# A convolution with weights mixed per sample: taps ordered by output half, the middle tap row mixed by VectorE and ScalarE, row additions by DMA, outer rows rescaled by ScalarE

## Chip, cores and metric

One core of one Trainium2 chip. The metric is the device time of one launch in microseconds, of the single core, for all 16 samples.

## What is computed

```python
def _gn(v, G=32, eps=1e-5):            # normalise over groups of 8 channels
    g = v.reshape(B_, G, C_ // G, H_, W_)
    m, s = jnp.mean(g, axis=(2, 3, 4), keepdims=True), jnp.var(g, axis=(2, 3, 4), keepdims=True)
    return ((g - m) / jnp.sqrt(s + eps)).reshape(v.shape)

pooled = jnp.mean(_gn(x), axis=(2, 3))
att = jax.nn.sigmoid(pooled @ att_w.T + att_b)            # (16, 4)
agg_w = jnp.einsum('nk,kocij->nocij', att, weight)        # 3x3 weights of its own for each sample
out = x + conv3x3(_gn(x), agg_w)                          # padding 1
```

x is (16, 256, 56, 56) and weight (4, 256, 256, 3, 3), all float32.

## The kernel before

**Work of a sample.** The convolution is done in a transformed form along the height: blocks of M = 4 output rows are computed from NC = 6 points. For each point j the input rows are combined into V (operations `v_single`, `v_pair` on VectorE) and the three vertical taps into U (`u_pair`). Both are kept as the sum of a high and a low float16 part: ScalarE makes the high part (`v_high`, `u_high`), VectorE the rest (`v_low`, `u_low`). TensorE multiplies them (`group`): one group is one point of one half of the image (chunk 0 upper, chunk 1 lower) and one half o of the output channels. It has 18 matmuls: two halves c of the input channels, three horizontal taps, and three products of high and low parts. Groups are named (k, o), where k is 0 to 5 in chunk 0 and 6 to 11 in chunk 1, so a sample has 24.

**Back from the points to rows.** The results of points go through four banks and one spare of PSUM. ScalarE copies groups 0 and 1 of a chunk into the temporaries TA and TB (`take_first`), and groups 2 and 3 into the two inner rows of the result in X (`take_pair`). VectorE adds groups 2 and 3 onto TA and TB (`take_other`), adds TA and TB onto the inner rows (`add_rows`, two operations of half a chunk row each, line 780), and forms the two outer rows from groups 4 and 5 and TA, TB (`take_edge`). A group with k of 4 or 5 can only start when `take_other` of the group two before it has read its bank.

**Weights.** At the start the four weight sets are in SBUF. For each sample TensorE mixes them with the attention values (`mix_tile`): nine tiles of 512 columns, the four 32-row bands side by side. In the first samples the weights are float32; two tiles per sample are then split into two float16 parts (`w_aside_too`, `w_high`, `w_low`), and a split tile takes 12 matmuls. ScalarE copies each mixed tile from PSUM to G (`take_taps`), from which `u_pair` reads.

**Statistics.** ScalarE sums x and its squares piece by piece (`sums`, `squares`; a piece is chunk and channel half), VectorE forms the group statistics in some 25 small steps, GpSimd sums the logits over partitions (`weigh`), ScalarE normalises (`norm`).

**Around a sample.** X holds two samples. GpSimd adds the input onto the finished rows by an accumulating DMA (`add_input`, line 1382, 784 KB, four per sample: chunk, half). SyncE stores the sum (`store`, line 402) and then loads the sample after next into the same place (`load`, line 399), which waits for the store:

```python
for o in range(CT):
    sp.wait_ge(x_added[chunk][o], n * 16 + 16)
    store(n, b, chunk, o)
if more:
    for c in range(CT):
        sp.wait_ge(stored[chunk][c], n * 16 + 16)
        load(n + 2, b, chunk, c)
```

**Order.** Each engine works through a list of calls written out by hand, one for the first sample and one (`epoch`) for the later ones. Semaphores count what each engine has done; tables such as `TAKES_DVE` give the count at which an item is reached. An engine that waits holds up everything behind it in its list, and the same is true of the DMA lists of SyncE and GpSimd. The sample n + 1 is begun inside the epoch of n.

Of the kernel before, what the change touches and what calls it, by code (L numbers as in the profile page):

```python
# [6 lines left out]
P = 128  # L7
# [18 lines left out]
WG = CT * KS * TAPS  # L26
# [9 lines left out]
ATT_SCALE = 2048.0  # L36
W_TOP = 2.0 ** 14
# [30 lines left out]
]  # L71
E_LATER = [
# [3 lines left out]
]  # L76
E_ORDER = (E_FIRST, E_LATER)
V_LO_FIRST = [
    (0, 4), (0, 3), (0, 1), (0, 2), (0, 0), (0, 5), (1, 2), (1, 1), (1, 3), (1, 4), (1, 0), (1, 5)
]  # L80
V_LO_SECOND = [
    (0, 1), (0, 3), (0, 2), (0, 4), (0, 5), (0, 0), (1, 1), (1, 2), (1, 3), (1, 5), (1, 4), (1, 0)
]
V_LO_LATER = [
    (0, 2), (0, 1), (0, 3), (0, 4), (0, 5), (0, 0), (1, 1), (1, 2), (1, 3), (1, 5), (1, 4), (1, 0)
]
V_LO = (V_LO_FIRST, V_LO_SECOND, V_LO_LATER)
U_LO_FIRST = [
    (1, 1), (0, 1), (0, 2), (1, 2), (1, 3), (0, 5), (1, 5), (0, 3), (1, 4), (0, 0), (0, 4), (1, 0)
]  # L90
U_LO_SECOND = [
    (0, 1), (0, 2), (1, 1), (1, 2), (1, 3), (0, 3), (1, 4), (1, 0), (0, 0), (0, 4), (1, 5), (0, 5)
]
U_LO_LATER = [
    (0, 1), (0, 2), (1, 1), (1, 3), (1, 2), (0, 3), (1, 4), (1, 0), (0, 0), (0, 4), (1, 5), (0, 5)
]
U_LO = (U_LO_FIRST, U_LO_SECOND, U_LO_LATER)
V_HI_FIRST = [
    (0, 4), (0, 3), (0, 1), (0, 2), (0, 0), (0, 5), (1, 1), (1, 2), (1, 3), (1, 4), (1, 0), (1, 5)
]  # L100
V_HI_SECOND = [
    (0, 2), (0, 1), (0, 3), (0, 4), (0, 0), (0, 5), (1, 2), (1, 1), (1, 3), (1, 4), (1, 5), (1, 0)
]
V_HI_LATER = [
    (0, 1), (0, 2), (0, 3), (0, 4), (0, 0), (0, 5), (1, 2), (1, 1), (1, 3), (1, 4), (1, 5), (1, 0)
]
V_HI = (V_HI_FIRST, V_HI_SECOND, V_HI_LATER)
U_HI_FIRST = [
    (0, 1), (0, 2), (1, 1), (1, 2), (1, 5), (1, 3), (0, 5), (0, 0), (1, 4), (1, 0), (0, 3), (0, 4)
]  # L110
U_HI_LATER = [
    (0, 1), (0, 2), (1, 1), (1, 2), (1, 3), (1, 0), (1, 5), (0, 3), (1, 4), (0, 5), (0, 0), (0, 4)
]
# [1334 lines left out]
```

## Time and profile before

| | |
|---|---|
| three timed runs | 1294.37, 1295.03, 1295.25 us (median 1295.03) |
| span of the profiled execution | 1293.8 us (the median of the runs is 1.2 us longer) |
| TensorE matmul | 1257.1 us busy, 97% |
| VectorE | 1182.8 us, 91% |
| ScalarE | 952.0 us, 74% |
| GpSimd | 73.5 us, 6% |
| chain that ended last | PE 70%, DVE 11%, ACT 8%, DMA 5% |
| accumulating DMA queue (q0) | 49.78 MB, 22.7% of 16 engines |

In the profile PE is TensorE, PEld its weight loads, DVE VectorE, ACT ScalarE, POOL GpSimd and SP SyncE. L503 is line 503 of the kernel. The shares are means over the span; the rows further down show single stretches.

### The profile page before, as it was taken

What the parts mean: (1) busy time and instruction counts of PE and PEld (TensorE: products, weight loads), DVE (VectorE), ACT (ScalarE), POOL (GpSimd) and SP (SyncE); (2) the same over time, 40 slices, a digit from 0 to 9 for tenths busy, and PEclk for the clock granted to TensorE, in tenths of its full rate; (3) what the DMA queues carried; (4) which work ended last, traced back from release to release, by engine and by line L of the source; (5) the groups of instructions that cost most, each with busy time, mean ns of one, the idle gap of its engine ahead of it and who ended that gap; (6) DMA issues with size and microseconds to landing.
All of it is one profiled execution on the core that took longest, in us unless ns stands there. A gap on an engine that the chain in (4) does not pass through costs nothing.

```text
span 1293.8 us, 22659 instructions
## 1 busy us (share of the span) xinstructions
PE 1257.1 (97%) x8612; PEld 724.6 (56%) x8612; DVE 1182.8 (91%) x1791; ACT 952.0 (74%) x1540; POOL 73.5 (6%) x99
## 2 busy tenths in 40 slices
PE   2899999999999999999999999999999999999999
PEld 0455555555555555555555555555555555555555
DVE  6999999999999998989989898998989999898993
ACT  4986796977968687786868778777786868768531
POOL 0000000000000000000000000000000000000000
PEclk9999999999999999999999999999999999999999
DMA  9315645457454545535355553545535355553345
GB/s 379 127 66 154 184 109 141 159 151 218 107 133 126 148 135 154 153 76 140 96 150 154 130 133 92 132 129 154 153 76 145 95 149 151 154 126 81 92 110 146
DMA packets 31212, 178.15 MB, mean 138 GB/s; under 512 B 3712, under 2 KB 4224, under 8 KB 28800
## 3 DMA queue, kind: packets, MB, share of 16 engines
q1 hardware_dynamic: 20880, 117.49, 24.6%
q0 software_dynamic: 8928, 49.78, 22.7%
q10 hardware_dynamic: 1296, 9.44, 1.7%
q8 instruction: 69, 1.13, 0.4%
q14 instruction: 39, 0.32, 0.1%
HBM read 115.87 MB, written 51.38 MB: 129 GB/s over the span
## 4 chain that ended last, share of the span: by engine, by line
PE 70%; DVE 11%; ACT 8%; DMA 5%; issue 5%; SPq 0%; DVEq 0%; ACTq 0%; POOL 0%
PE pM L503 56%; PE pS L503 8%; PE pG L474 6%; DMA X<-x_cols_dram 3%; DMA X<-x_flat_dram 3%; ACT X L1105 2%; DVE E L663 2%; ACT Vs L1047 1%; DVE T L626 1%; DVE Us L676 1%; DVE Vs L681 1%; DVE T L657 1%; DVE E L649 1%; ACT unused L1136 1%; DVE X L792 1%
## 5 line engine op out<-in xcount | busy, mean ns | idle before, releaser
L503 PE MATMUL pM<-Vs,Us 128*128 128x385 f16 (+1 forms) x6048 | 1008.7, 328 | 4.7 <-DVE Us L676 2.3
L503 PEld LDWEIGHTS pM<-Vs,Us 128*128 128x128 f16 x6048 | 590.3, 98 | 416.2 <-issue 13.3
L1047 ACT CAST Vs<-E 128x784 f16<-128x784 f32 x192 | 159.0, 842 | 129.8 <-PE pM L503 52.2
L626 DVE SCALAR_TENSOR_TENSOR T<-X 128x784 f32<-128x784 f32 x192 | 180.3, 967 | 17.6 <-ACT X L1105 16.2
L681 DVE TENSOR_TENSOR Vs<-E,Vs 128x784 f16<-128x784 f32 x192 | 182.5, 968 | 1.9 <-ACT Vs L1047 1.8
L1062 ACT ACTIVATE Us<-E 128x768 f16<-128x768 f32 x120 | 97.7, 838 | 91.1 <-DVE E L663 90.7
L503 PE MATMUL pS<-Vs,Us 128*128 128x385 f16 (+1 forms) x864 | 150.0, 328 | 0.7 <-ACT TA L1075 0.7
L474 PE MATMUL pG<-W,D 128*32 128x512 f16 (+1 forms) x1628 | 104.2, 411 | 28.1 <-DVE D L762 24.1
L649 DVE SCALAR_TENSOR_TENSOR E<-T 128x784 f32<-128x784 f32 x128 | 119.1, 972 | 2.2
L1136 ACT ACTIVATE unused<-X,small 128x784 int8<-128x784 f32 x120 | 113.8, 948 | 7.4
L663 DVE SCALAR_TENSOR_TENSOR E<-G,T 128x768 f32<-128x768 f32 x128 | 117.0, 955 | 2.2
L503 PEld LDWEIGHTS pS<-Vs,Us 128*128 128x128 f16 x864 | 84.4, 98 | 58.8 <-issue 1.5
L676 DVE SCALAR_TENSOR_TENSOR Us<-E,Us 128x768 f16<-128x768 f32 x120 | 111.8, 952 | 1.5
L1123 ACT ACTIVATE unused<-X 128x784 int8<-128x784 f32 x120 | 102.2, 852 | 14.0 <-DMA X<-x_cols_dram 11.5
L1105 ACT ACTIVATE X<-X,small 128x1624 f32<-128x1624 f32 x64 | 108.1, 1732 | 5.3 <-DVE small L741 5.2
L1382 POOL DMA_DIRECT2D X<-x_flat_dram x62 | 55.1, 888 | 684.6 <-DVE X L792 396.9
L1083 ACT ACTIVATE X<-pM,small 128x392 f32<-128x392 f32 x112 | 63.4, 580 | 37.2 <-PE pM L503 37.1
L474 PEld LDWEIGHTS pG<-W,D 128*32 128x32 f16 (+1 forms) x1628 | 42.9, 99 | 85.2 <-DVE D L762 24.1
L1099 ACT ACTIVATE G<-pG 128x512 f32<-128x512 f32 x144 | 83.0, 600 | 5.7 <-PE pG L474 2.5
L657 DVE SCALAR_TENSOR_TENSOR T<-G 128x768 f32<-128x768 f32 x64 | 61.0, 953 | 4.4 <-ACT G L1099 2.6
L626 DVE SCALAR_TENSOR_TENSOR E<-X,T 128x784 f32<-128x784 f32 x64 | 62.4, 975 | 2.2
L676 DVE SCALAR_TENSOR_TENSOR Us<-G,Us 128x768 f16<-128x768 f32 x60 | 55.8, 951 | 0.0
(89 smaller groups left out, 687.6 us busy)
## 6 DMA issues: line engine op xcount, KB each, us to landing
X<-x_cols_dram SPq DMA_DIRECT2D x64, 840.0 KB, 5.8
X<-x_flat_dram POOLq DMA_DIRECT2D x62, 784.0 KB, 8.0
out_dram<-X SPq DMA_DIRECT2D x62, 784.0 KB, 4.1
W<-w_dram SPq DMA_DIRECT2D x9, 1024.0 KB, 19.4
G<-W ACTq DMA_DIRECT2D x9, 1024.0 KB, 7.3
X<-x_flat_dram SPq DMA_DIRECT2D x2, 784.0 KB, 4.9
out_dram<-X SPq DMA_DIRECT2D x2, 392.0 KB, 3.3
out_dram<-X SPq DMA_DIRECT2D x4, 196.0 KB, 2.7
```

Source lines behind the costliest of these rows:

```text
L474: mm = pe.matmul(pG[CI * j:CI * (j + 1), m % MIX_BANKS, :], held, moved, start=(not a and not b), stop=(a != 0), tile_position=(0, CI * j))
L503: mm = pe.matmul(bank(k, o)[:, TR * first:TR * last], Us[:, j, a, c, o, kx, :], v_in(j, b, c, kx), start=(at < 2 and i == 0), stop=(i == 3 ...
L626: return dve.scalar_tensor_tensor(out=dst, in0=a, scalar=scale, in1=d, op0=ALU.mult, op1=ALU.add)
L649: dve.scalar_tensor_tensor(out=dst, in0=T2[:, :], scalar=POINT[j + m], in1=T1[:, :], op0=ALU.mult, op1=ALU.add).then_inc(e_ready, 1)
L663: dve.scalar_tensor_tensor(out=dst, in0=G[:, c, :, 1, :], scalar=scale, in1=halves(t), op0=ALU.mult, op1=last).then_inc(e_ready, 1)
L676: dve.scalar_tensor_tensor(out=u_flat(j, 1, c), in0=src, scalar=scale, in1=u_flat(j, 0, c), op0=ALU.mult, op1=ALU.subtract).then_inc(u_lo, 1)
L681: dve.tensor_tensor(v_out(j, 1), e_buf(n, ("V", chunk, j)), v_out(j, 0), ALU.subtract).then_inc(v_lo, 1)
L1047: act.copy(v_out(j, 0), e_buf(n, ("V", chunk, j))).then_inc(v_hi, 1)
L1062: act.activation(u_flat(j, 0, c), src, ACT.Copy, scale=scale).then_inc(u_hi, 1)
L1105: act.activation(y, y, ACT.Identity, bias=shift[:, c:c + 1], scale=rstd[:, c:c + 1]).then_inc(normed[chunk], 1)
L1123: act.activation(unread(), src, ACT.Copy, scale=1.0 / (H * W), accum_out=s1[:, c, 2 * chunk + h:2 * chunk + h + 1]).then_inc(sums_ready, 1)
L1136: act.activation(unread(), src, ACT.Square, bias=nk[:, c:c + 1], accum_out=s2[:, c, 2 * chunk + h:2 * chunk + h + 1]).then_inc(sums_ready, 1)
```

## The change

1. **Taps by output half.** U and G are ordered by o first. The mixed tiles of half 0 (0 to 2) and half 1 (3 to 5) are apart, so groups of half 0 need only their own tiles. The scale of the weights in the first sample is found for each half by itself.
2. **Middle tap row.** Only the tap rows 0 and 2 are mixed by TensorE: six tiles. For row 1 ScalarE begins (`begin_part`, one copy with a scale per half) and VectorE adds the other three weight sets (`add_part`, three per half). Attention is now held as four values on every partition.
3. **Inner rows.** `add_rows` becomes one accumulating DMA per chunk and half on GpSimd's list, from TT (TA and TB side by side) onto the two inner rows. `take_first` of the next chunk waits for it.
4. **Outer rows.** The factors of the rows are chosen so that the inner rows need none; the outer rows then need one, which ScalarE applies in X (`scale_edge`, eight per sample). `add_input` waits for it.
5. **Lists.** All lists are written anew. On TensorE the epoch runs from group (6,1) to group (5,1) of the next sample, without a gap between samples, with the tiles spread between the groups 9 to 1. Small statistics steps stand between large operations of VectorE, and the two stages of `v_pair` and `u_pair` are calls of their own.

```diff
-        G = sb("G", [P, CT, CT, KS, TAPS], F32)
+        G = sb("G", [P, CT, KS, HALF], F32)
+        W_PART = sb("W_PART", [P, CT, K, HALF], F32)
...
+            def add_part(n, o, k):
...
+                combine(taps(o, 1), W_PART[:, o, k, :], att4[:, k:k + 1], taps(o, 1)).then_inc(part_added, 1)
...
+            def scale_edge(n, b, k, o):
+                r, scale = (0, 1.0 / B2) if k % NC == 4 else (M - 1, A2)
+                y = out_rows(b, k // NC, o, r)
+                act.wait_ge(dve_took, reached(TAKES_DVE, n, [("edge", k, o)]))
+                act.mul(y, y, scale).then_inc(edge_scaled, 1)
...
+            def begin_part(n, o):
...
+                act.activation(taps(o, 1), W_PART[:, o, 0, :], ACT.Copy, scale=att4[:, 0:1]).then_inc(part_begun, 1)
...
                 if k >= NC:
-                    act.wait_ge(dve_took, dve_count(n, [("edge", edge, o), ("rows", at, o)]))
+                    act.wait_ge(dve_took, reached(TAKES_DVE, n, [("edge", edge, o)]))
+                    act.wait_ge(rows_added[0][o], 16 * (n + 1))
...
         @block.gpsimd
         def _(pool):
+            def add_rows(n, b, k, o):
+                chunk = k // NC
+                pool.wait_ge(dve_took, reached(TAKES_DVE, n, [("other", k - 1, o), ("other", k, o)]))
+                pool.dma_start(y_flat(b, chunk, o)[:, U:(M - 1) * U], TT[:, o, :, :].rearrange("p i u -> p (i u)"),
+                               accum_op=ALU.add).then_inc(rows_added[chunk][o], 16)
+
             def add_input(n, b, chunk, o):
 
                 k = NC * chunk
-                pool.wait_ge(dve_took, dve_count(n, [("rows", k + 3, o), ("edge", k + 4, o), ("edge", k + 5, o)]))
+                pool.wait_ge(rows_added[chunk][o], 16 * (n + 1))
+                pool.wait_ge(edge_scaled, reached(EDGES_SCALED, n, [(k + 4, o), (k + 5, o)]))
                 pool.dma_start(y_flat(b, chunk, o), x_flat[n][:, o, chunk, :],
                                accum_op=ALU.add).then_inc(x_added[chunk][o], 16)
...
+EDGES_SCALED_LATER = [
+    (0, 4, 1), (0, 4, 0), (0, 5, 1), (0, 5, 0), (0, 11, 0), (0, 10, 1), (0, 10, 0), (0, 11, 1)
+]
```

**Where the change moves instructions: GpSimd, one sample.** Before, the list of a sample holds the sum of logits (ISA) and the four `add_input`:

```order
L1387 ISA small<-small 128x4 [waits weighed_ready]
L1382 DMA X<-x_flat_dram 128x1568 [waits dve_took] x4
L1387 ISA small<-small 128x4 [waits weighed_ready]
L1382 DMA X<-x_flat_dram 128x1568 [waits dve_took] x4
L1387 ISA small<-small 128x4 [waits weighed_ready]
```

In the change the rows of one sample are these (X<-TT is `add_rows`, rows_added00 the semaphore of chunk 0, half 0):

```order
L1892 DMA X<-TT 128x784 [waits dve_took] x2
L1905 ISA small<-small 128x4 [waits weighed_ready]
L1900 DMA X<-x_flat_dram 128x1568 [waits edge_scaled,rows_added00]
L1900 DMA X<-x_flat_dram 128x1568 [waits edge_scaled,rows_added01]
L1892 DMA X<-TT 128x784 [waits dve_took] x2
L1900 DMA X<-x_flat_dram 128x1568 [waits edge_scaled,rows_added10]
L1900 DMA X<-x_flat_dram 128x1568 [waits edge_scaled,rows_added11]
```

The row additions of the lower half now stand behind the two input additions of the upper half, which wait for ScalarE's scaling.

**ScalarE, ahead of the second half of the upper chunk's groups.** Before, in sample 2: `take_pair` (3,0), then `sums` (L1123) and `squares` (L1136) of piece (1,0) of the next sample, `take_pair` (3,1), then piece (1,1):

```order
L1083 ACTIVATE X<-pM,small 128x392 [waits e_ready,group_done]
L1123 ACTIVATE unused,s<-X 128x784 [waits sums_ready,x_in10,mean_ready]
L1123 ACTIVATE unused,s<-X 128x784 [waits sums_ready]
L1136 ACTIVATE unused,s<-X,small 128x784 [waits x_in10,sums_ready,shift_ready,mean_ready]
L1136 ACTIVATE unused,s<-X,small 128x784 [waits sums_ready]
L1083 ACTIVATE X<-pM,small 128x392 [waits e_ready,group_done]
L1123 ACTIVATE unused,s<-X 128x784 [waits sums_ready,x_in11,mean_ready]
L1123 ACTIVATE unused,s<-X 128x784 [waits sums_ready]
```

In the change, in sample 2, between `take_pair` (3,0) and `take_pair` (3,1) (both L1563) stand `squares` (L1635) of the pieces (1,1) and (0,0):

```order
L1563 ACTIVATE X<-pM,small 128x392 [waits e_ready,group_done]
L1635 ACTIVATE unused,small<-X,small 128x784 [waits x_in11,sums_ready,shift_ready,dve_step]
L1635 ACTIVATE unused,small<-X,small 128x784 [waits sums_ready]
L1635 ACTIVATE unused,small<-X,small 128x784 [waits x_in00,sums_ready,shift_ready,dve_step]
L1635 ACTIVATE unused,small<-X,small 128x784 [waits sums_ready]
L1563 ACTIVATE X<-pM,small 128x392 [waits e_ready,group_done]
L1526 CAST Vs<-E 128x784 [waits e_ready,group_done]
```

What stands ahead of `take_pair` (3,1) is now the piece (1,1), where before it was (1,0).

**ScalarE, around the mixing.** In the change the last `scale_edge` of the upper chunk, (5,0) (the second L1570 below), stands behind the copies of groups 8 and 9 (L1563) and of two mixed tiles (L1582, `take_taps`) of the next sample:

```order
L1570 ACTIVATE X<-X 128x392 [waits dve_took] x2
L1593 ACTIVATE G<-W_PART,small 128x768 [waits dve_step,u_lo]
L1563 ACTIVATE X<-pS,small 128x392 [waits e_ready,group_done]
L1526 CAST Vs<-E 128x784 [waits e_ready,group_done] x2
L1563 ACTIVATE X<-pM,small 128x392 [waits e_ready,group_done] x3
L1582 ACTIVATE G<-pG 128x512 [waits mixed,u_lo] x2
L1570 ACTIVATE X<-X 128x392 [waits dve_took]
L1593 ACTIVATE G<-W_PART,small 128x768 [waits dve_step,u_lo]
```

This operation did not exist before; the upper chunk's `add_input` for half 0 comes behind it.

## Rows read from the trace of the kernel before

**Rows 1.** Busy time by engine in the stretch from one mix to the next, sample 5.

```profile
core 0: us, PE busy (x) PEld busy (x) DVE busy (x) ACT busy (x) POOL busy (x), PEclk, DMA share, GB/s
423.85:500.98 77.13, 77.13 (x544) 44.90 (x548) 71.75 (x111) 58.71 (x97) 4.63 (x5) 1.00 0.49 130
```

**Rows 2.** Chain that ended last, in order of time: start us, us, what.

```profile
51.79 4.80 PE pM L503 x18
...
423.85 5.94 PE pG L474 x108
...
438.78 47.39 PE pM L503 x288
```

**Rows 3.** Timeline of GpSimd: start us, us, operation, count, idle before and releaser.

```profile
447.86 0.89 POOL L1382 DMA_DIRECT2D X<-x_flat_dram  x1 [25.95 <-DVE X L792]
454.93 0.87 POOL L1382 DMA_DIRECT2D X<-x_flat_dram  x1 [6.18 <-issue]
...
490.46 0.92 POOL L1382 DMA_DIRECT2D X<-x_flat_dram  x1 [3.45 <-DVE X L780]
497.86 0.88 POOL L1382 DMA_DIRECT2D X<-x_flat_dram  x1 [6.48 <-issue]
```

**Rows 4.** Waits of GpSimd: us in total, times, longest.

```profile
POOL X L1382 <- issue: 196.8, 31, 7.2
```

**Rows 5.** Timeline of SyncE's DMA issues around the first pair of rows 3.

```profile
454.63 9.21 SPq L402 DMA_DIRECT2D out_dram<-X  x2
463.89 4.03 SPq L399 DMA_DIRECT2D X<-x_cols_dram  x2
```

**Rows 6.** DMA queues and issues: count, KB each, median us to landing.

```profile
q0 software_dynamic: 8928, 49.78, 22.7%
...
X<-x_cols_dram SPq DMA_DIRECT2D x64, 840.0 KB, 5.8
X<-x_flat_dram POOLq DMA_DIRECT2D x62, 784.0 KB, 8.0
out_dram<-X SPq DMA_DIRECT2D x62, 784.0 KB, 4.1
```

**Rows 7.** Timeline of ScalarE: sums, squares and output copy of one sample.

```profile
469.85 0.86 ACT L1123 ACTIVATE unused<-X 128x784 int8<-128x784 f32 x1 [0.82 <-DMA X<-x_cols_dram]
...
471.89 0.95 ACT L1136 ACTIVATE unused<-X,small 128x784 int8<-128x784 f32 x1
...
473.91 0.57 ACT L1083 ACTIVATE X<-pM,small 128x392 f32<-128x392 f32 x1
```

**Rows 8.** Timeline of TensorE: a float32 tile in the first sample's mixing.

```profile
36.59 1.07 PE L474 MATMUL pG<-W,D 128*32 128x512 f32 x8 [2.06 <-ACT G L1099]
```

**Rows 9.** Groups by line and shape: busy us, mean ns of one.

```profile
L663 DVE SCALAR_TENSOR_TENSOR E<-G,T 128x768 f32<-128x768 f32 x128 | 117.0, 955 | 2.2
...
L1062 ACT ACTIVATE Us<-E 128x768 f16<-128x768 f32 x120 | 97.7, 838 | 91.1 <-DVE E L663 90.7
...
L1083 ACT ACTIVATE X<-pM,small 128x392 f32<-128x392 f32 x112 | 63.4, 580 | 37.2 <-PE pM L503 37.1
...
L780 DVE SCALAR_TENSOR_TENSOR X<-TB,X 128x392 f32<-128x392 f32 x64 | 35.8, 559 | 0.5
L780 DVE SCALAR_TENSOR_TENSOR X<-TA,X 128x392 f32<-128x392 f32 x64 | 35.8, 559 | 0.0
...
L930 DVE SCALAR_TENSOR_TENSOR W<-G,small,W 128x2048 f16<-128x2048 f32 x9 | 21.1, 2344 | 0.0
```

**Rows 10.** Stretches around the first group; columns as in rows 1 (the seventh is the clock).

```profile
49.50:51.80 2.30, 0.01 (x1) 0.04 (x2) 2.17 (x4) 2.27 (x7) 0.00 (x0) 1.00 0.01 4
51.80:54.90 3.10, 3.10 (x10) 1.44 (x11) 3.07 (x4) 3.07 (x6) 0.00 (x0) 0.50 0.00 0
```

More of the change, by code:

```diff
@@ new lines, in places @@
+def places(first, later, last=None, has=None):
+    order = []
+    for n in range(N):
+        now = last if last and n == N - 1 else later
+        for ahead, *item in (first if n == 0 else now):
+            sample = ahead if n == 0 else n + ahead
+            if sample < N and (has is None or has(sample, *item)):
+                order.append((sample, *item))
+    return {item: i + 1 for i, item in enumerate(order)}, order
+GROUPS_AT_FIRST = [
[4 rows of a table added]
+]
+GROUPS_AT_LATER = [
[3 rows of a table added]
+]
+GROUPS_AT = places(GROUPS_AT_FIRST, GROUPS_AT_LATER)
@@ new lines, with is_split @@
+EDGES_SCALED = places(EDGES_SCALED_FIRST, EDGES_SCALED_LATER)
+TILES = (
+    (0,), (0,), (0,), (1,), (1,), (1,),
+)
+PART = 512
+TAKES = len(TILES)
+SPLIT = ((5, 4), (3, 2), (1, 0))
+def is_split(n, at):
+    return n < len(SPLIT) and at < len(SPLIT[n])
+W_HI_FIRST = [
+    (0, 1), (0, 0)
+]
+W_HI_LATER = [
+    (0, 1), (0, 0)
+]
+W_HI = places(W_HI_FIRST, W_HI_LATER, None, is_split)
+W_LO_FIRST = [
+    (0, 0), (0, 1)
+]
+W_LO_LATER = [
+    (0, 1), (0, 0)
+]
+W_LO = places(W_LO_FIRST, W_LO_LATER, None, is_split)
@@ new lines, in conv_kernel @@
+        biased = small[:, 4:8]
+        ex = small[:, 8:12]
+        att4 = small[:, 12:16]
+        mask = small[:, 16:20]
+        weighed = small[:, 20:24]
+        logit = small[:, 24:28]
+        ws_all = small[:, 28:32]
+        sums8 = small[:, 32:36]
+        nk = small[:, 36:38]
+        total = small[:, 38:40]
+        own = small[:, 40:42]
+        off_sq = small[:, 42:44]
+        rstd = small[:, 44:46]
+        shift = small[:, 46:48]
+        off = small[:, 48:50]
+        sq = small[:, 50:52]
@@ new lines, in _ @@
+            squares(1, 1, 0, 1)
+            sums(1, 1, 0, 0)
+            u_high(0, 0, 3)
+            u_high(0, 0, 1)
+            u_high(0, 0, 4)
+            take_taps(0, 5)
+            squares(1, 1, 1, 0)
+            take_first(0, 1, 0)
+            u_high(0, 0, 0)
+            take_taps(0, 3)
+            u_high(0, 0, 2)
+            sums(1, 1, 1, 1)
+            squares(1, 1, 1, 1)
+            take_first(0, 0, 0)
+            u_high(0, 1, 1)
+            sums(1, 1, 1, 0)
+            u_high(0, 1, 3)
@@ L1345, in _ @@
[L1345 to L1346 removed]
             take_first(0, 6, 0)
             norm(1, 1, 0, 0)
[L1349 to L1356 removed]
+            exponential(1)
+            scale_edge(0, 0, 5, 1)
+            norm(1, 1, 0, 1)
+            take_first(0, 6, 1)
@@ new lines, in _ @@
+            scale_edge(0, 0, 4, 1)
+            take_first(0, 7, 0)
+            begin_part(1, 0)
+            take_first(0, 7, 1)
+            v_high(0, 1, 0)
+            take_pair(0, 0, 8, 0)
+            v_high(0, 1, 5)
+            norm(1, 1, 1, 1)
+            take_taps(1, 2)
+            v_high(1, 0, 1)
+            take_pair(0, 0, 9, 1)
+            take_pair(0, 0, 9, 0)
+            take_taps(1, 1)
+            v_high(1, 0, 4)
+            take_taps(1, 0)
+            begin_part(1, 1)
```

1680 lines of the change are left out of this document (1005 added, 675 removed), and 36 rows, old and new, of tables (E_FIRST, E_LATER, E_MADE_FIRST, E_MADE_LATER).

## Prediction

> **What bounds the kernel now.** I read first the table of stretches: from sample 5 on, the stretch between two mixes is 77.13 us long, and TensorE is busy for all of it at full granted clock [rows 1]. VectorE is busy for 71.75 us and ScalarE for 58.71 us of the same stretch. The chain that ended last says the same [rows 2]: 5.94 us of mixing (108 matmuls), then groups without a gap, 47.39 us for 16 of them, so 2.962 us each and 71.1 us for the 24 of a sample. The first group starts at 51.79 us.
>
> Next I looked for the transfers that hang behind a finished sample, since the change adds to them. GpSimd's timeline [rows 3] shows four accumulating transfers per sample, issued in pairs. The second of a pair starts 7.1 to 7.4 us after the first; the wait list puts 31 such waits, 6.35 us on average, to "issue", so to no engine [rows 4]. SyncE's timeline tells when the first landed: its store starts at 454.63, and 0.30 us later, at 454.93, the second addition starts [rows 3, 5]. So on this queue one addition starts only when the one ahead has landed. The second of a pair lands at 463.5 (the start of the two stores, 454.63, plus 9.21, less the 0.34 of the issue), 8.6 us after its start; the first took 6.8 us. Store and reload follow: 4.1 and 5.8 us [rows 6]. Before, this hardly costs anything: ScalarE waits 0.82 us for the reloaded input [rows 7].
>
> **The change part by part.**
>
> *Mixing on TensorE.* A split tile costs 5.94 / 9 = 0.66 us, a float32 tile 1.07 us [rows 2, 8]. Before, samples 1 to 4 hold 7, 5, 3, 1 float32 tiles of nine (30.2 us together, at 1.06) and eleven samples cost 5.94: 95.5 us. Now there are six tiles: samples 1 and 2 cost 5.6 and 4.8 us, thirteen samples 3.96: 61.8 us. 33.7 us come off TensorE; its stretch becomes 71.1 + 3.96 = 75.1 us.
>
> *VectorE.* Eight half-row additions per sample go (`add_rows`, 71.6 us in all, 4.5 per sample) and six `add_part` come. They have the shape of the 955 ns operation on G [rows 9]: 5.7 us, and 0.5 us for three more small attention steps. Interleaving small steps and beginnings with ends removes waits for itself, at most the 5.4 us idle of the stretch. So VectorE needs about 73.5 of 75.1 us: tight, not the bound. In the first two samples two `w_low` of 2.3 us [rows 9] make it equal to TensorE.
>
> *ScalarE.* Three `take_taps` of 0.6 go; two `begin_part` (0.84, as the copy L1062) and eight `scale_edge` come (0.58, as the output copy L1083) [rows 9]: +4.5 us on 58.7, no bound by itself. It works in order, so its place in the list matters.
>
> *Start.* By the number of VectorE operations up to the first `u_low` I get about 6 us more work than before, against some 7 us that VectorE idled there. The last input load in two parts and a weight scale for each half belong here; the bytes loaded are the same, and SyncE's order of stores and reloads stays. I keep 52 us, with 3 us either way.
>
> *GpSimd's queue.* Two row additions of 392 KB, half of an input addition, come in ahead of each pair of those, in one list with them (order rows of GpSimd, above). The 62 additions take 22.7% of 16 engines' span [rows 6], 4.7 us each while 6.8 pass to landing; a half-size one needs 2.4 less, 4.4 to 5 us. Bounds: 2.4 us shorter than a full one at either end, so 4.4 alone and 6.2 beside stores and loads; at worst as long as a full one, 7.1 to 8.6. I take 5.5 to 6, since reloads run beside them.
>
> *Who is behind them.* `scale_edge` of (5,0) stands behind the second `take_taps` on ScalarE, and the first input addition waits for it. Both input additions of the upper half, two row additions and then the two of the lower half must pass in that order, each after the landing of the last. Behind the last one are store, reload, and then `squares` (1,1) of the sample that is loaded, which now stands ahead of `take_pair` (3,1) (order rows of ScalarE). That copy releases `take_other` (3,1), and this releases group (5,1). One round, from the landing of this piece of X:
> - two `squares` pieces at 2.03 us each [rows 7], `take_pair` 0.6, `take_other` 0.6: 5.3 us, then group (5,1) can start;
> - nine groups 26.7, three tiles 2.0, and 1.6 us because TensorE has paused: after the 2.3 us idle ahead of the first group the granted clock was 0.50, its lower level (1.2 GHz), for 3.1 us [rows 10], and the first group took 4.80 us in place of 2.96 [rows 2], of which I take 1.6: 35.6;
> - the copy from the bank 0.6, `scale_edge` 0.6, GpSimd's start 0.4: 37.2;
> - queue: 7.1 (first input addition), 8.9 (second, beside a store), 6.0 and 5.5 (rows), 7.1 (first of the lower half): 71.8, start of the last addition;
> - landing 8.6, store 4.1, reload 5.8, SyncE 0.3: 90.6 us.
>
> So a round takes **90.6 us** where TensorE alone needs 75.1 and before takes 77.1. The smaller wait on the way (row addition, then `take_first` (0,0), group (2,0)) falls into the same time.
>
> *The sum.* Sample 0: first group 52, 20 groups 59.2, 4 lost, five tiles 4.9, copy and scaling 1.4: 121.5; queue and reload (53.4): 175 when the first late piece lands. Thirteen more rounds: 1178, plus 4 for the float32 tiles and the resplitting of the first two samples. After the last landing: 5.3, nine groups and the pause 28.3, six tiles 4.0, 28 groups 82.9, about 5 at `take_first`, 3.1 end: 129. Together 1486 us against the profiled span of 1293.8; the median of the runs is 1.2 above that span. I say **1487 us**.
>
> A rule speaks the other way. The trace's additions of 784 KB took 8.0 us to landing by the median, the stores 4.1 and the loads 5.8 [rows 6]. The Trainium skill, DMA: Bandwidth & Descriptors, section on the anatomy of one DMA, gives about 2.0 us plus bytes over 436 GB/s per transfer, so an estimate of 3.8, 3.8 and 4.0 us for the three hops, 11.7 in all. By that figure the piece would be there before it is asked for and the run would end at 1260; the trace does not agree, with 18.5 us for the three hops.
>
> **The rivals.**
>
> *A, as summed.* For it: 31 of 31 pairs. Within it: if the row additions cost the queue only their 0.9 us of issue [rows 3], the scaling of (10,0) decides instead, the round is 85 us and the time 1408; if each row addition takes as long as a full one, 94.5 us and 1540.
>
> *B, the new additions overlap freely.* The pair waits would have to be a matter of those pairs alone. Then the last scaling, (11,1), starts the reload: it stands five operations behind the copy of group (1,0), at 26.6 us after the mix starts; with 18.8 + 0.4 us of transfer and 33.6 to the mix the round is 79.4 us, the time 1329, and 1305 without the clock pauses. Against it: rows 3 to 5.
>
> *C, faster: the piece is there in time.* Place: `squares` (1,1) on ScalarE. Group (5,1) is due 48.4 us after the mix starts (six tiles, 15 groups), the landing 5.3 ahead of it, and (11,1) is scaled at 26.6. If the piece lands within 16.5 us after `scale_edge` (11,1), the group is not late, TensorE bounds all stretches, and the time is 52 + 4 + 384 groups 1137.4 + 61.8 + 3.1, some 1260 us with the 1.2. From about 18.5 us on, this is no faster than before. For it: the tight stretch of before holds with 0.8 us of waiting. Against it: 8.6, 4.1 and 5.8 us alone make 18.5, without any queue. The Trainium skill's figures above would make it so.
>
> *D, the change does less than it says.* TensorE's part is certain from the order (72 matmuls for 108). If VectorE's additions or the pauses cost more than I think, the time lies above 1545.
>
> **How the numbers follow.** A has 0.78, B 0.10, C 0.07, D 0.05. A measurement of this kernel can tell about 0.2% (2.6 us) from no change. Faster: C, 0.07. Same: the low end of B, 0.02. Slower: 0.91. A's own range is 1400 to 1545; the outer part of it is already half in D, so I reach down to B: 1305 to 1545.
>
> **What would show it.** In the profile after: GpSimd waits by "issue" in front of nearly every addition, each starting just after a landing; SyncE's stores 7 to 9 us apart, the reload of (1,1) last; ScalarE waiting some 8 us per sample for x_cols_dram ahead of L1635; TensorE idle ahead of one group per sample, with a slice of lower granted clock behind it; TensorE's busy share near 83%, mixing at 3.96 us per sample. Wrong if the stretches are near 75 to 77 us (C), if additions start less than 3 us after one another (B), or if TensorE waits mainly for VectorE.

## The result and the profile after

The changed kernel takes 1585.5 us (1583.49 to 1591.94), the kernel before 1295.14 us in the same comparison: 1.225 times as long, interval 1.2226 to 1.2278. The prediction was 1487 us, with a range of 1305 to 1545. So the direction holds, and the time lies 40 us above the range.

The page of the changed kernel answers to [rows 6]. It gives the instructions, the busy time of each engine, the granted clock by slice, and the issues with their median to landing:

```profile
span 1583.1 us, 22055 instructions
...
PE 1288.2 (81%) x8088; PEld 722.0 (46%) x8088; DVE 1181.6 (75%) x1819; ACT 972.1 (61%) x1593; POOL 126.0 (8%) x170
...
PEclk9998899898989989899898998989889898898998
...
X<-x_cols_dram SPq DMA_DIRECT2D x63, 840.0 KB, 6.7
X<-x_flat_dram POOLq DMA_DIRECT2D x62, 784.0 KB, 8.0
out_dram<-X SPq DMA_DIRECT2D x62, 784.0 KB, 4.1
X<-TT POOLq DMA_DIRECT2D x62, 392.0 KB, 5.9
```

TensorE is busy for 81% where it was 97%, and no other engine is busier. X<-TT are the row additions. Their median of 5.9 us looks like the 5.5 to 6 of the prediction, and it hides the point, since the four of a sample have different neighbours. GpSimd's timeline of one round, and of the end of the run, shows it (start, us, operation, count, idle before and its releaser), and answers to [rows 3]:

```profile
414.22 0.92 POOL L1900 DMA_DIRECT2D X<-x_flat_dram  x1 [16.63 <-ACT X L1570]
421.35 0.88 POOL L1900 DMA_DIRECT2D X<-x_flat_dram  x1 [6.21 <-issue]
430.10 0.89 POOL L1892 DMA_DIRECT2D X<-TT  x1 [7.87 <-issue]
439.07 0.88 POOL L1892 DMA_DIRECT2D X<-TT  x1 [8.08 <-issue]
444.94 0.89 POOL L1900 DMA_DIRECT2D X<-x_flat_dram  x1 [4.99 <-ACT X L1570]
452.24 0.88 POOL L1900 DMA_DIRECT2D X<-x_flat_dram  x1 [6.41 <-issue]
...
510.29 0.91 POOL L1900 DMA_DIRECT2D X<-x_flat_dram  x1 [16.69 <-ACT X L1570]
...
1559.53 0.89 POOL L1900 DMA_DIRECT2D X<-x_flat_dram  x1 [24.48 <-ACT X L1570]
1566.66 0.88 POOL L1900 DMA_DIRECT2D X<-x_flat_dram  x1 [6.24 <-issue]
```

The six additions behind one another are those of the chain that the prediction laid out: (0,0), (0,1), rows (9,0), rows (9,1), (1,0), (1,1). They wait for "issue" or for the scaling on ScalarE (L1570), and 38.0 us lie between the first and the last. The row addition at 430.10 holds the queue for 8.97 us, half as many bytes as the one ahead of it, which held it for 8.75. SyncE's timeline tells what ran beside it (as [rows 5]):

```profile
421.05 9.10 SPq L610 DMA_DIRECT2D out_dram<-X  x2
430.19 4.16 SPq L606 DMA_DIRECT2D X<-x_cols_dram  x2
451.94 9.12 SPq L610 DMA_DIRECT2D out_dram<-X  x2
461.11 4.04 SPq L606 DMA_DIRECT2D X<-x_cols_dram  x2
```

The row addition runs beside the second of the two stores and two reloads of 840 KB. The first reload starts at 430.19, with it, and the second 3.8 us later (4.16 less 0.34 for its own issue), when that store has landed. The last reload of the round, of piece (1,1), is the second of those at 461.11; it is what ScalarE waits for. On ScalarE and TensorE of the same round:

```profile
438.86 0.59 ACT L1556 ACTIVATE TT<-pM,small 128x392 f32<-128x392 f32 x1 [7.80 <-DMA X<-TT]
...
443.75 0.51 ACT L1570 ACTIVATE X<-X 128x392 f32<-128x392 f32 x1
...
471.73 0.95 ACT L1635 ACTIVATE unused<-X,small 128x784 int8<-128x784 f32 x1 [11.97 <-DMA X<-x_cols_dram]
...
498.43 0.94 ACT L1570 ACTIVATE X<-X 128x392 f32<-128x392 f32 x2
...
509.10 0.52 ACT L1570 ACTIVATE X<-X 128x392 f32<-128x392 f32 x1
```

```profile
439.60 28.91 PE L733 MATMUL pM<-Vs,Us 128*128 128x392 f16 x162 [6.91 <-ACT TT L1556]
477.35 8.08 PE L733 MATMUL pM<-Vs,Us 128*128 128x392 f16 x36 [8.84 <-DVE TT L864]
```

TensorE stops twice a round. The stop of 8.84 us ahead of group (5,1), called the late group from here on, is the forecast one: reload, `squares` (1,1) at 471.73, copy of (3,1), `take_other`, group at 477.35. The stop of 6.91 us is `take_first` (0,0), which waits for the row addition of 430.10 to land, just ahead of 438.86. Behind it on ScalarE stand the scalings of the lower edges, (10,0) at 443.75, and for that one the first lower input addition waits (444.94). Over the run (waits: us in total, times, longest):

```profile
POOL X L1892 <- issue: 258.6, 32, 9.7
...
DVE TT L864 <- ACT X L1563: 207.5, 28, 14.7
POOL X L1900 <- issue: 199.5, 31, 7.3
ACT unused L1635 <- DMA X<-x_cols_dram: 175.6, 14, 14.0
PE pM L733 <- DVE TT L864: 131.9, 14, 10.9
ACT TT L1556 <- DMA X<-TT: 130.5, 16, 14.2
...
PE pM L733 <- ACT TT L1556: 116.5, 16, 12.7
```

TensorE's largest wait stands there against VectorE (L864), which the prediction named as a sign of being wrong. But this `take_other` has itself just waited for ScalarE's copy (L1563, the line of 207.5 us), and the copy stands behind the `squares` that wait for the reload. So this is the forecast chain and no lack of VectorE time.

The stretch behind the first stop, and one round from late group to late group (columns as in [rows 1]; the seventh is the clock):

```profile
439.60:468.51 28.91, 28.91 (x162) 16.45 (x162) 22.64 (x27) 17.07 (x33) 2.98 (x4) 0.93 0.72 170
...
477.35:574.00 96.65, 79.60 (x505) 44.73 (x506) 71.36 (x111) 60.63 (x102) 7.53 (x9) 0.91 0.48 120
```

Nine groups behind a stop take 28.91 us at a mean granted clock of 0.93, between its two levels (1.2 and 2.4 GHz); in the first sample 162 matmuls take 26.82 us at full clock. The round is 96.65 us long and TensorE busy for 79.60 of it.

### The profile page after: what moved, and what is told of

Read it like the earlier page. It is cut to its first block and busy times, and to the rows that moved or that the text cites. A ratio compares the mean times of both kernels' runs of the same rounds, so it can differ in the third digit from the quotient of the medians.

```text
span 1583.1 us, 22055 instructions
## 1 busy us (share of the span) xinstructions
PE 1288.2 (81%) x8088; PEld 722.0 (46%) x8088; DVE 1181.6 (75%) x1819; ACT 972.1 (61%) x1593; POOL 126.0 (8%) x170
## 5 line engine op out<-in xcount | busy, mean ns | idle before, releaser
L733 PE MATMUL pM<-Vs,Us 128*128 128x385 f16 (+1 forms) x6048 | 1070.3, 340 | 248.4 <-DVE TT L864 131.9
L733 PEld LDWEIGHTS pM<-Vs,Us 128*128 128x128 f16 x6048 | 604.2, 101 | 711.3 <-issue 339.8
L864 DVE SCALAR_TENSOR_TENSOR TT<-pM,small,TT 128x392 f32<-128x392 f32 x112 | 68.1, 621 | 208.8 <-ACT X L1563 207.5
L1635 ACT ACTIVATE unused<-X,small 128x784 int8<-128x784 f32 x120 | 113.6, 946 | 179.3 <-DMA X<-x_cols_dram 175.6
L864 DVE SCALAR_TENSOR_TENSOR T<-X 128x784 f32<-128x784 f32 x192 | 180.4, 968 | 11.9 <-ACT X L1598 11.8
L1526 ACT CAST Vs<-E 128x784 f16<-128x784 f32 x192 | 155.3, 838 | 17.6 <-DVE E L864 17.4
L1556 ACT ACTIVATE TT<-pM,small 128x392 f32<-128x392 f32 x112 | 63.4, 578 | 165.9 <-DMA X<-TT 130.5
L864 DVE SCALAR_TENSOR_TENSOR E<-T 128x784 f32<-128x784 f32 x128 | 123.0, 965 | 0.2 <-issue 0.2
L1598 ACT ACTIVATE X<-X,small 128x1624 f32<-128x1624 f32 x63 | 108.0, 1737 | 24.1 <-DVE small L1062 24.1
L1622 ACT ACTIVATE unused<-X 128x784 int8<-128x784 f32 x120 | 102.5, 854 | 5.2
L1892 POOL DMA_DIRECT2D X<-TT x62 | 54.8, 884 | 618.7 <-DVE TT L864 335.9
L1563 ACT ACTIVATE X<-pM,small 128x392 f32<-128x392 f32 x112 | 63.1, 580 | 65.6 <-PE pM L733 65.6
L704 PE MATMUL pG<-W,D 128*32 128x512 f16 (+1 forms) x1104 | 75.8, 410 | 32.6 <-DVE D L1112 32.5
L864 DVE SCALAR_TENSOR_TENSOR G<-W_PART,small,G 128x768 f32<-128x768 f32 x96 | 97.1, 1011 | 6.4 <-ACT G L1593 6.4
L1582 ACT ACTIVATE G<-pG 128x512 f32<-128x512 f32 x96 | 56.9, 593 | 36.2 <-PE pG L704 36.2
```

The lines of the kernel that those rows point to most:

```text
L704: mm = pe.matmul(pG[CI * j:CI * (j + 1), m % MIX_BANKS, :], held, moved, start=(not a and not b), stop=(a != 0), tile_position=(0, CI * j))
L733: mm = pe.matmul(bank(k, o)[:, TR * first:TR * last], Us[:, o, j, a, c, kx, :], v_in(j, b, c, kx), start=(at < 2 and i == 0), stop=(i == 3 ...
L864: return dve.scalar_tensor_tensor(out=dst, in0=a, scalar=scale, in1=d, op0=ALU.mult, op1=ALU.add)
L1526: act.copy(v_out(j, 0), e_buf(n, "V", chunk, j)).then_inc(v_hi, 1)
L1556: act.activation(dst, bank(k, o), ACT.Copy, scale=unscale(n, o, k % NC)).then_inc(act_took, 1)
L1598: act.activation(y, y, ACT.Identity, bias=shift[:, c:c + 1], scale=rstd[:, c:c + 1]).then_inc(normed[chunk], 1)
```

## Experiments

A round is taken in all runs from GpSimd's attention reductions: (start of the last − start of the first after 150 us) / 13; for the changed kernel (1464.01 − 204.61) / 13 = 96.9 us. From late group to late group it is (1448.18 − 186.65) / 13 = 97.0. The ratios are to the kernel before, with their 95% intervals.

| run | us | ratio | round, us | clock |
|---|---|---|---|---|
| changed kernel | 1585.5 | 1.2226–1.2278 | 96.9 | 0.915 |
| e1 queue room 640 | 1410.2 | 1.0872–1.0906 | 85.3 | 0.960 |
| e2 rows on VectorE | 1469.0 | 1.1314–1.1382 | 89.6 | 0.946 |
| e3 scaling early | 1469.0 | 1.1315–1.1363 | 89.4 | 0.940 |
| e4 squares late | 1468.7 | 1.1313–1.1351 | 88.5 | 0.947 |
| e5 rows between | 1516.7 | 1.1683–1.1728 | 92.0 | 0.932 |
| e6 e3 + e4 + e5 | 1377.5 | 1.0619–1.0651 | 82.6 | 0.970 |
| e7 e1 + e3 + e4 | 1290.3 | 0.9938–0.9972 | 77.3 | 0.997 |
| e8 e7 + e2 | 1301.4 | 1.0033–1.0063 | 78.0 | 1.000 |
| e9 e1 + e3 | 1404.0 | 1.0828–1.0860 | 85.3 | 0.966 |
| e10 e7, tuned | 1276.2 | 0.9839–0.9872 | 75.8 | 0.999 |
| e11 room 4096 | 1410.0 | 1.0875–1.0908 | 85.2 | 0.961 |
| e12 e10, room 512 | 1334.9 | 1.0282–1.0318 | 79.4 | 0.990 |

### e1: more room for GpSimd's transfer lists

```diff
-dynamic_dma_scratch_size=512
+dynamic_dma_scratch_size=640
-D32 = sb("D32", [P, CI], F32)
+D32 = colT
...
+                if name == "turn" and n <= len(SPLIT):
+                    dve.wait_ge(mixed, n * TAKES)
```

> The changed kernel with 640 in place of 512 bytes per partition set aside for GpSimd's transfer lists (the float32 copy of the weighted selector shares the transposed sums' tile to make room). Theory A, the queue has room for one addition only: with a quarter more room a second addition can be under way, the spacings of additions fall from 7.4, 8.8 and 9.3 us to 1 to 4 us wherever the work itself is ready, the part from the first upper addition to the last lower one falls from 38.6 us to 20 to 28, the round from 97.0 to 79 to 87 us, the time to 1330 to 1445 us. Rival B, the additions are slow because the 16 engines or the memory are shared with stores and reloads: spacing unchanged, 1585 us within 0.5%. Rival C, an accumulating transfer is never started before the one ahead has landed, whatever the room: also unchanged, and told from B by spacings that still equal the landing times.

Measured 1410.2 us, round 85.3: theory A by its time and round, and rivals B and C fall. GpSimd's timeline of one round:

```profile
717.27 1.84 POOL L1902 DMA_DIRECT2D X<-x_flat_dram  x2 [16.72 <-ACT X L1572]
724.63 0.87 POOL L1894 DMA_DIRECT2D X<-TT  x1 [5.53 <-issue]
729.49 0.89 POOL L1894 DMA_DIRECT2D X<-TT  x1 [3.99 <-issue]
740.80 0.88 POOL L1902 DMA_DIRECT2D X<-x_flat_dram  x1 [10.43 <-ACT X L1572]
741.95 0.89 POOL L1902 DMA_DIRECT2D X<-x_flat_dram  x1 [0.27 <-issue]
```

Two additions now start 0.6 us apart and a third waits 5.5 us, until the first has landed: with a quarter more room two are under way, not one. Of the three spacings only the first fell as far as A gave. The queue no longer decides. The first lower addition waits 10.43 us for a scaling on ScalarE, and this is (10,0), whose row in ScalarE's timeline is this:

```profile
739.62 0.51 ACT L1572 ACTIVATE X<-X 128x392 f32<-128x392 f32 x1
```

This is the prediction's variant of A, "the scaling of (10,0) decides instead, the round is 85 us and the time 1408". It came out within 0.4 us of the round and 2 us of the time, and part of that is luck. With the prediction's 31.9 us from the late group to the first upper addition and 24.1 from the last lower one to the late group, the variant leaves 29.0 between; e1 has 33.1, 27.8 and 24.7 (means of 13 rounds), as its two lower additions overlap and land later.

### e11: room for all

```diff
-dynamic_dma_scratch_size=512
+dynamic_dma_scratch_size=4096
-W_PART = sb("W_PART", [P, CT, K, HALF], F32)
+W_PART = sb("W_PART", [P, CT, K - 1, HALF], F32)
...
-combine(taps(o, 1), W_PART[:, o, k, :], att4[:, k:k + 1], taps(o, 1))
+combine(taps(o, 1), W_PART[:, o, min(k, K - 2), :], att4[:, k:k + 1], taps(o, 1))
```

> The changed kernel with 4096 bytes for the transfer lists and no other change of order. It leaves out a quarter of the middle row's weights (the fourth kernel's part is neither loaded nor held, the third's stands in for it) to make the room; so the output is another one and the load at the start is 768 KB shorter, at most some 3 us. Theory A, room: each addition starts when its own data are ready, so that no wait on issue is left (640 bytes left one of 4 to 5.5 us ahead of each row addition); the last lower addition 3 to 5 us earlier than with 640 bytes, round 80 to 84 (TensorE waits for the piece behind the late scaling and the early squares still), time 1330 to 1390. Rival B, four additions at once only share the engines, each takes as long as they did one after another: round 85 to 97, time 1400 to 1585. Rival C2, a fixed number of two, whatever the room: as with 640 bytes, 1400 to 1415.

Measured 1410.0 us, round 85.2, the time that rival C2 gave, but not by its mechanism: four additions are issued within 3.6 us, so there is no fixed number of two. GpSimd's timeline of e11:

```profile
631.20 1.80 POOL L1900 DMA_DIRECT2D X<-x_flat_dram  x2 [16.68 <-ACT X L1570]
632.30 2.49 POOL L1892 DMA_DIRECT2D X<-TT  x2
654.73 0.87 POOL L1900 DMA_DIRECT2D X<-x_flat_dram  x1 [19.93 <-ACT X L1570]
656.03 0.87 POOL L1900 DMA_DIRECT2D X<-x_flat_dram  x1 [0.43 <-issue]
```

Both this and e1 have 24.7 to 24.8 us from the first upper to the last lower addition, since both wait there for the scaling of (10,0). Theory A's 80 to 84 us a round forgot that wait. e11 also keeps D32 in its own tile, so the tile that D32 shares in e1 is not what made e1's time. What the additions gain in starts they lose partly in length: the median row addition takes 5.9 us to landing with room for one, 8.0 with two, 9.9 with up to four at once.

### e2, e3, e4: one part of the chain taken out at a time

e2 gives `add_rows` back to VectorE (`TAKES_DVE` gets its "rows" entries, GpSimd's list and `rows_added` go). e3 moves the scaling that heads the queue:

```diff
                 scale_edge(n, b, 5, 1)
+                scale_edge(n, b, 5, 0)
...
                     take_taps(n + 1, 1)
-                scale_edge(n, b, 5, 0)
```

e4 moves the squares of the last reloaded piece (and their entry in `SUMS_LATER`):

```diff
                 if more:
-                    squares(n + 1, 1 - b, 1, 1)
                     squares(n + 1, 1 - b, 0, 0)
                 take_pair(n, b, 3, 1)
...
                     squares(n + 1, 1 - b, 1, 0)
+                    sums(n + 1, 1 - b, 1, 0)
+                    squares(n + 1, 1 - b, 1, 1)
                     sums(n + 1, 1 - b, 1, 1)
-                    sums(n + 1, 1 - b, 1, 0)
```

> The changed kernel with the inner rows' second parts added by VectorE again (eight half-row additions per sample, placed behind the edges), so that the queue carries the four input additions alone. Theory A, the round is a chain in which the row additions are one part and the late scaling of (5,0) and the early squares of the reloaded piece are others: ScalarE no longer waits 7.8 us for a row addition ahead of the first copy, so the first lower input addition starts about 7.8 us earlier in the round; round 89 us in place of 97.0, time about 1475 us (1450 to 1500). Rival R, the row additions are the whole cause: stretches of 75 to 79 us as before the change, time 1260 to 1330. Rival V, VectorE gains nothing back and becomes the bound: its busy share above 95% and the time above 1300 with TensorE waiting mainly for VectorE's own operations.

> The changed kernel with the scaling of edge (5,0) moved ahead, right behind that of (5,1), which ScalarE does 10.6 us earlier in the round (498.43 against 509.10 in the round from 477.35). Theory A, the scaling of (5,0) heads the queue of additions and with it the loop: the first upper addition starts about 10.4 us earlier, every round is 10.4 us shorter, 86.6 us, time about 1440 us (1425 to 1465). Rival W, the loop runs by the row addition that ScalarE's first copy waits for and the queue's head has slack: under 2 us per round, 1560 to 1587. Rival K, the pauses and the lower clock are what costs: unchanged within 0.5%.

> The changed kernel with the squares of the last reloaded piece (1,1) moved on ScalarE from ahead of the copy of group (3,1) to behind the squares and sums of (1,0). Theory A, that piece holds ScalarE up and with it the copy that releases group (5,1): TensorE's wait ahead of that group goes, ScalarE waits later, in front of the conversions of the lower half's inputs, so that three or four groups run ahead of the wait; round 87 to 93 us, time 1445 to 1535. Rival L, the lateness is only handed on to the next wait: round 96 to 97.5, time 1570 to 1590, the wait ahead of (5,1) replaced by one of the same length at a later group. Rival F, without this wait nothing is late: 1260 to 1330.

All three came to 1469 us, 7.3 to 8.4 us a round less.

In e2 that is theory A's 1450 to 1500. R, the additions as the whole cause, would have been below 1330, and V falls with VectorE busy for 84%. A had the whole gain in the queue. By the means of 13 rounds 5.0 us came off between the first upper and the last lower addition (33.6 for 38.6) and 2.6 behind it (23.0 for 25.6), where the reload of (1,1) takes 4.5 us to landing in place of 7.2: a row addition also lengthens the reload that it runs beside. Without any row addition on the queue 174 us of the loss are still there. What is left of the chain is the late scaling (33.3 us from the late group to the first addition), the four input additions and the early squares. That these carry the 174 us is read from the pieces; e2 together with e3 and e4 was not run at 512 bytes.

In e3 the gain is 7.5 in place of 10.4 us, and the time 4 us beyond the range given. On the mean the first upper addition starts 9.4 us earlier after the late group (23.5 for 32.9), but this earlier head of the queue meets (1,0) unscaled, and 40.8 us lie between the first upper and the last lower addition where it was 38.6. W and K fall.

In e4 the gain is in A's range, and L and F fall. The wait ahead of (5,1) is gone from the list of waits, and of the two stops the one at `take_first` is left (waits of TensorE in e4):

```profile
PE pM L733 <- ACT TT L1556: 122.7, 28, 12.9
...
PE pM L733 <- DVE Vs L922: 26.8, 14, 4.3
```

### e5: the row additions away from the reloads

```diff
                 add_input(n, b, 0, 0)
-                add_input(n, b, 0, 1)
                 if more:
                     add_rows(n, b, 9, 0)
                     add_rows(n, b, 9, 1)
+                add_input(n, b, 0, 1)
+                if more:
                     add_input(n, b, 1, 0)
```

> The changed kernel with GpSimd's list in another order: the two row additions of the lower half stand behind the first upper input addition in place of behind the second, so that no reload runs beside the first of them. Theory A with the size found in the changed kernel's trace (a row addition takes 5.5 us without reloads, 9.3 us beside two): the spacing behind the first row addition falls to 5 to 6 us, the last lower input addition starts 6 to 7 us earlier in the round, round 90 to 91 us, time about 1494 us (1480 to 1515). Rival Q, the 9.3 us belong to a half-size addition as such and not to what runs beside it: spacing stays near 9 us, round 96 to 97.5, time 1570 to 1590. Rival M, the delay only moves to the input addition that now meets the reloads (16 us in place of 9): 1570 to 1600.

GpSimd's timeline of one round of e5:

```profile
683.97 0.92 POOL L1900 DMA_DIRECT2D X<-x_flat_dram  x1 [14.56 <-ACT X L1570]
691.19 0.87 POOL L1892 DMA_DIRECT2D X<-TT  x1 [6.29 <-issue]
697.77 0.89 POOL L1892 DMA_DIRECT2D X<-TT  x1 [5.71 <-issue]
701.98 0.88 POOL L1900 DMA_DIRECT2D X<-x_flat_dram  x1 [3.33 <-issue]
709.27 0.89 POOL L1900 DMA_DIRECT2D X<-x_flat_dram  x1 [6.41 <-ACT X L1570]
723.43 0.87 POOL L1900 DMA_DIRECT2D X<-x_flat_dram  x1 [13.27 <-issue]
```

A row addition without reloads beside it holds the queue for 6.6 us (beside a store) and 4.2 us (alone), so Q falls: the 9.3 are a matter of neighbours. But M's mechanism is there too: the reloads that start from 709 on now meet the input addition (1,0), which takes 14.2 us in this round and 12.7 on the mean, in place of 7.2.

The 1516.7 us lie between A's range and M's. By the means of 13 rounds the round is 4.8 us shorter: 1.2 of them from the late group to the first addition (31.7 for 32.9), 1.2 in the queue (37.4 for 38.6) and 2.5 behind the last addition (23.1 for 25.6). The last part is the reload of (1,1), 4.9 us to landing in place of 7.2. A left out the input addition (0,1), which the move puts 10 us later in the round, and with it its store and reload. That reload lands at 723.42; ScalarE's `sums` of it (L1622) start then, and TensorE's stop moves to the group behind them, (2,1):

```profile
723.49 0.86 ACT L1622 ACTIVATE unused<-X 128x784 int8<-128x784 f32 x1 [14.38 <-issue]
...
726.86 16.62 PE L733 MATMUL pM<-Vs,Us 128*128 128x392 f16 x90 [12.58 <-ACT TT L1556]
```

The Trainium skill, DMA: Bandwidth & Descriptors, section Issuing engines are not separate DMA queues, says that transfers issued by different engines run on the same 16 DMA engines and interleave. By that rule a transfer beside others is longer, whoever issued it, and the traces agree: 4.2 us alone and 9.3 beside a store and reloads for the same 392 KB, 7.2 and 12.7 for the same 784 KB.

### e6 to e9: do the savings add?

e6 is e3, e4 and e5 together; e7 is e1, e3 and e4; e8 is e7 with e2; e9 is e1 and e3.

> The changed kernel with the scaling of (5,0) early, the squares of (1,1) late and the row additions between the input additions, the queue's room as it was. Theory A, the round is one chain and the three savings add: 8 (scaling, as measured alone), 8 (squares, as measured alone) and 6.5 us from 97.0 make 74.5, so that TensorE's own 75.1 us bound it: round 75 to 78, time 1262 to 1310. Rival S, the savings overlap, since each alone gave about 8.3 us a round whatever the move: round 82 to 89, time 1370 to 1470. Rival V, VectorE at its 73.5 us and the new waits keep TensorE from closing up: 1310 to 1370.

> The changed kernel with 640 bytes for the transfer lists, the scaling of (5,0) early and the squares of (1,1) late; GpSimd's list as in the changed kernel. Theory A: the round of 85.6 us that more room alone gave, less about 8 for the scaling and with three or four groups of slack behind the late group, is below TensorE's 75.1 us, which then bounds it: round 75 to 78, time 1262 to 1305, TensorE's busy share above 96%. Rival S, the savings overlap: 1330 to 1410. Rival V, VectorE's order bounds it: 1305 to 1330 with TensorE waiting for VectorE's own operations and not for copies.

> As the run before (640 bytes, scaling early, squares late), but with the inner rows' second parts added by VectorE again, so that the queue carries four additions per sample. Theory A: no transfer is late, and VectorE's 73.5 us and the 4.5 us of the row additions make 78: round 77 to 80, time 1295 to 1340, slower than the run before by 1 to 4% though its queue is emptier. Rival T, VectorE's additions fit into its gaps and TensorE bounds it: 1262 to 1290. Rival S, the remaining waits on transfers are still there: above 1340.

> The changed kernel with 640 bytes for the transfer lists and the scaling of (5,0) early; the squares of (1,1) stay ahead of the copy of group (3,1). Theory A, the chain of the round adds up: from the late group 22.5 us to the first upper addition, 24.7 to the last lower one (as with 640 bytes alone), 25.6 to the group make 72.8 us, below TensorE's 75.1; so the wait ahead of (5,1) goes almost wholly, and VectorE's wait for the channel means (46 us in all with the squares late) goes too: round 75 to 77, time 1270 to 1295. Rival S, as in the run of three moves the savings overlap: round 78 to 83, time 1310 to 1385, with TensorE still waiting for the copy's follower ahead of (5,1).

With the old room the savings overlap (e6, rival S: 82.6 us a round). e9 shows one place where they do: with room for two the early scaling of (5,0) gives 0.4% in time and nothing in the round, since the first lower addition still waits 21.54 us for (10,0) (GpSimd's timeline of e9):

```profile
622.49 1.83 POOL L1901 DMA_DIRECT2D X<-x_flat_dram  x2 [6.85 <-ACT X L1572]
...
656.00 0.89 POOL L1901 DMA_DIRECT2D X<-x_flat_dram  x1 [21.54 <-ACT X L1572]
```

Theory A for e9 counted on the queue alone and missed this; rival S held in its mechanism, though 1404 us lie above its range. It takes the late squares besides to break the loop behind (10,0): e7, 1290.3 us, in theory A's range and for the first time below the kernel before, by 0.3 to 0.6%. TensorE is busy for 95%, just under the share that A gave. e8 says what the row additions by DMA are worth once little waits for them: given back to VectorE they make it 1301.4 us, 0.9% more, just under theory A's 1 to 4%. VectorE is then busy for 1232.5 of 1300.5 us.

### e10 and e12: the order tuned, with and without the room

e10 is e7 with

```diff
                     scale_edge(n, b, 11, 0)
+                    scale_edge(n, b, 10, 0)
...
-                    scale_edge(n, b, 10, 0)
```

and VectorE's `channel_mean` and what hangs on it behind `v_end` (1,4) and `v_low` (1,3). e12 is e10 with 512 bytes and D32 in its own tile.

> As the run with 640 bytes, early scaling and late squares, and besides: the scaling of (10,0) right behind that of (11,0), so that the first lower input addition can start about 3 us earlier, and VectorE's channel means two operations later, behind work that is ready. Theory A, what is left of 1290 over TensorE's sum of about 1262 is VectorE's wait for the means (3.3 us a round) and the late reload of (1,0) behind it: time 1270 to 1285, 0.4 to 1.5% under the run before it. Rival V, VectorE's 73.5 us in its order set the 76.2 us stretch themselves: 1287 to 1294, no difference. Rival N, the later means make the norms and with them the next sample late: 1295 to 1320.

> The run of 1276 us with the transfer lists' room back at 512 bytes (the selector's float32 copy in its own tile again), the order of all engines as there. Theory A, room for one addition at a time is a cause of its own, whatever the order on the engines: the six additions take 36 to 39 us again from the first upper to the last lower one, the reloaded piece lands about 81 us after the late group of the round before, and the late squares give three or four groups of slack, 8 to 10 us: round 78 to 83, time 1310 to 1385. Rival O, the order on ScalarE was the whole cause and the queue's room matters only beside it: 1272 to 1285, the spacings of the additions 7 to 9 us without TensorE waiting.

e10 takes 1276.2 us, 0.986 of the kernel before (0.9839 to 0.9872), in theory A's range; V and N fall. The stretch between two samples, as in [rows 1]:

```profile
649.93:725.39 75.46, 75.46 (x505) 43.55 (x503) 71.28 (x110) 60.62 (x102) 7.55 (x9) 1.00 0.59 153
```

TensorE is the bound again, at full clock. The two edits of e10 weren't tried apart. e12, with every engine in e10's order and room for one addition, loses 59 us again (1334.9, 79.4 a round, theory A; O falls): GpSimd waits 287.3 us for issue ahead of row additions and 205.9 ahead of input additions, ScalarE 75.4 for the reload. So the room is a cause of its own. The order on ScalarE is another: at 640 bytes it makes the difference between e1 and e7, 120 us.

## Why the prediction was too small

**Held.** TensorE's own part: a stretch of 75.1 us was forecast, 75.5 is what e10 runs. VectorE was forecast at 73.5 us and is busy for 71.3 there, ScalarE at 63.2 and 60.6. The first group starts at 52.07 us (52). One addition at a time on GpSimd's queue, the order of the six, the head at the scaling of (5,0) (510.29, behind L1570 at 509.10), the reload of (1,1), `squares`, `take_pair` and `take_other` (3,1), group (5,1): each is in the trace where the prediction put it, and e2, e3 and e4 each move the time by taking out one of them. TensorE's share is 81% (near 83%). Rounds of 97 us leave no room for B and C.

For C the prediction also named 11.7 us for addition, store and reload, an estimate from the figure that the Trainium skill, DMA: Bandwidth & Descriptors, section Anatomy of one DMA, gives for GpSimd's path; the prediction took it for SyncE's store and reload as well. The changed kernel does not agree with the estimate: its medians for the three are 8.0, 4.1 and 6.7 us.

**Missed: the size of a round.** By its own steps, means over 13 rounds:

| piece | forecast | measured |
|---|---|---|
| late group to first upper addition | 31.9 | 32.9 |
| first to second upper addition | 7.1 | 7.4 |
| second upper to first row addition | 8.9 | 8.8 |
| first row addition | 6.0 | 9.3 (9.0 to 10.2) |
| second row addition, to (1,0) | 5.5 | 5.9 |
| (1,0) to (1,1) | 7.1 | 7.2 |
| (1,1) to late group | 24.1 | 25.6 |
| round | 90.6 | 97.0 |

The step that failed is the price of the first row addition, "I take 5.5 to 6, since reloads run beside them": it holds the queue for 9.3 us. Its upper bound, 7.1 to 8.6 for a full addition, failed too, since none of the 62 additions of the kernel before runs beside a reload. In [rows 3, 5] the second of a pair has landed before the reload starts, at 463.89. A bound from such rows is no bound for a transfer that is moved beside two reloads of 840 KB. That is 3.3 us of the 6.4. Of the 1.5 behind the last addition 1.0 lie in the transfers: the reload of (1,1) lands 19.8 us after that addition starts, where 18.8 were forecast. It takes 7.2 us where 5.8 were put in, beside the next sample's row addition (3,0), and 4.5 in e2, where there is none.

**Mis-told: the smaller wait.** That the wait for the row addition, then `take_first` (0,0) and group (2,0), "falls into the same time" is true of TensorE's stop, which fills time that the queue needs anyway, though it makes two stops a sample where one was forecast. But the same wait holds up the scalings behind `take_first` on ScalarE: the 5.9 us behind the second row addition end with the scaling of (10,0) (4.99 <-ACT), not with its landing. The row addition itself lands 4.0 us after its start on the mean, so the forecast of 5.5 for this piece came near by luck. The prediction had (10,0) only as a variant; e1, e9 and e11 show it as a second bound of 85 us close behind the queue.

**Missed: the end.** From the late group at 1448.18 to the end 123.7 us were forecast and 134.9 measured. TensorE ends at 1569.2, 121.0 us after that group, where 120.6 were forecast; the term that failed is "3.1 end", which measured 13.9. The last sample's upper input additions start at 1559.53 and 1566.66 only, behind the same late scaling (the last two rows of GpSimd's timeline above), and their stores are issued from 1566.36 to 1575.37.

The sum closes. The 13 rounds are 83.7 us longer, less 4 that were put in for the first samples. The first late group is 6.3 later (186.65 for 180.3): some 1.2 up to the first addition, 2.7 in the queue, 2.6 behind it. The end is 11.2 longer. That makes 97 us on 1486.

## What to carry to other kernels

A transfer that is added to a queue costs what it costs beside its neighbours, and lengthens them in turn: take its price from a row where it runs beside the same loads, and where there is none, leave the bound open upward. Before work is moved to a queue, look at whether that queue starts one transfer while another is under way; here 128 bytes per partition for its lists and a handful of moved calls made 309 us of difference (1585.5 to 1276.2). When a loop has one late chain, look for the next one close behind it: taking out one part of the first (e2, e3, e4) gave 7 to 8 us a round whichever part it was, and the rest came only when both chains were broken.

## What the runs showed of the hardware that was not expected

How many accumulating transfers GpSimd can have under way goes with the bytes set aside for its lists: one with 512 per partition, two with 640, all four that were ready with 4096. The Trainium skill, DMA: Bandwidth & Descriptors, section SWDGE vs HWDGE vs iDMA, says that GpSimd appends what it computes for a transfer to rings in a part of SBUF set aside for them. The three runs fit this if the bytes that they vary are that part, which no run here shows by itself.

An accumulation of 784 KB took 7.2 us to the next start beside no other transfer and 12.7 beside a store and reloads (e5, mean); one of 392 KB 4.2 and 9.3. The neighbour pays too: the reload of (1,1), 840 KB, took 4.5 us to landing in e2 and 7.2 in the changed kernel, beside a row addition.
